# First convolution of an eight-core residual block: fourteen rows of one parity at a time instead of seven pairs of rows

### What is the reference?

```python
def _qconv(x, w):
    xq = _quant_ste(x, WL_A)
    wq = _quant_ste(w, WL_W)
    return jax.lax.conv_general_dilated(xq, wq, window_strides=(1, 1), padding=((1, 1), (1, 1)), dimension_numbers=('NCHW', 'OIHW', 'NCHW'))
...
identity = x
out = _qconv(x, w1)
out = _bn(out, gamma1, beta1)
out = jax.nn.relu(out)
out = _qconv(out, w2)
out = _bn(out, gamma2, beta2)
out = out + identity
return jax.nn.relu(out)
```

### What does the change do?

An image is still four pieces of 14 output rows, but a piece now holds the even or the odd rows of one half of the image: piece c is half c // 2, row parity c % 2. A product then has 14 rows of one column parity, 392 columns. The shared row products are made once for each half (six 392-column products in two PSUM banks of their own, `rows_psum`, with one set instead of two). The shared column products are made for pieces 0, 1 and 2 of every image (NESTED), two 392-column products each, in alternating banks of `cols_psum`, and are issued one piece before the own products of their piece. `copy_rows`, `copy_cols`, `add_cols` and `add_shared` replace the copies and additions of before in a new order on ScalarE and GpSimd. VectorE adds the rows for the next image after pieces 0 and 2 instead of 1 and 3. Of the first image, VectorE rounds rows 0 to 15 and ScalarE the rest; before, VectorE rounded all of it in three parts.

```diff
-AT_COL = (28, 0, 29, 1)
 HELD = 29
+
+
+TAP_COL = ((0, 29, 1), (28, 0, 29))
+OWN_TAPS = (((4, 0), (2, 1)), ((0, 28), (3, 29)))
...
-CP = PAIRS // CH
-CN = CP * W
-CN2 = CP * W2
-
-NESTED = [(p, c) for p in range(1, B) for c in (0, 2) if (p, c) != (B - 1, 2)]
+CP = PAIRS // 2
+CN = CP * W2
+
+NESTED = [(p, c) for p in range(B) for c in (0, 1, 2)]
...
-        cols = small(2 * 2 * CN2).rearrange("p (g r n) -> p g r n", g=2, r=2)
-
-        v12 = small(PAIRS // 2 * W2 + W2, F16).rearrange("p (h r b) -> p h r b", h=2, b=W2)
-        v12_odd = small((CP + 1) * W2, F16).rearrange("p (f r b) -> p f r b", f=2, b=W2)
+        cols = small(2 * CN).rearrange("p (g n) -> p g n", g=2)
+
+        v12 = small(3 * (CP + 1) * W2 // 2, F16).rearrange("p (c r b) -> p c r b", c=3, b=W2)
...
-        own_psum, shared_psum = (psum[:, 4 * k:4 * k + 4, :].rearrange("p (g b) (k n) -> p g (b k) n", g=2, k=2)
-                                 [:, :, :, 0:CN2] for k in range(2))
+        own_psum = psum[:, 0:4, 0:CN].rearrange("p (g k) n -> p g k n", g=2)
+        rows_psum = psum[:, 4:6, 0:CN]
+        cols_psum = psum[:, 6:8, 0:CN]
...
+        def y1_part(p, h, r):
+
+            return ring[:, slot_b(p), :].rearrange("p (r k h n) -> p r k h n", r=2, k=2, h=2)[:, r, :, h, :]
+
         def y1_chunk(g):
 
             p, c = divmod(g, CH)
-            return ring[:, slot_b(p), :].rearrange("p (x c n) -> p x c n", x=4, c=CH)[:, :, c, :]
-
-        def halves_before(p):
-
-            return 2 * (p - 1), len(FIRST) + 2 * (p - 1)
-
-        def half_free(p, h):
-
-            return (p - 1) * CH + 2 * h + 2
-
-        def odd_free(f):
-
-            p, c = NESTED[f - 2]
-            return p * CH + c + 1
+            return y1_part(p, c // 2, c % 2)
+
+        def nested(g):
+
+            return NESTED.index(divmod(g, CH)) + 1
...
+            def add_cols(p, c):
+                h, r = divmod(c, 2)
+                if p == 0:
+                    pool.wait_ge(first_ready, 1)
+                pool.wait_ge(q_ready, 2 * p + h + 1)
+                if p > 0:
+                    pool.wait_ge(cols_done, nested((p - 1) * CH + c))
+                rows = q[:, p % 2, PAIRS * h + r:PAIRS * h + r + PAIRS + 1:2, :]
+                nc.gpsimd.tensor_tensor(v12[:, c], rows[:, :, 0:W2], rows[:, :, HELD:HELD + W2],
+                                        ALU.add).then_inc(v12_ready, 1)
+
+            def add_shared(p, c):
+
+                n = nested(p * CH + c)
+                pool.wait_ge(rows_out, 2 * p + c // 2 + 1)
+                pool.wait_ge(cols_out, n)
+                nc.gpsimd.tensor_tensor(y1_part(p, c // 2, c % 2), y1_part(p, c // 2, 1),
+                                        cols[:, (n - 1) % 2:(n - 1) % 2 + 1].broadcast_to([P, 2, CN]),
                                         ALU.add).then_inc(summed, 1)
-                if c % 2 == 1 and p + 1 < B:
-                    h = c // 2
-                    pool.wait_ge(q_ready, halves_before(p + 1)[0] + h + 1)
-                    pool.wait_ge(shared_done, half_free(p + 1, h))
-                    add_cols(p + 1, h, 0, PAIRS // 2 + 1)
-                    if (p + 1, c - 1) in NESTED:
-                        add_cols_odd(p + 1, c - 1)
+
+            add_cols(0, 0)
+            add_cols(0, 1)
+            add_cols(0, 2)
+            for p in range(B):
+                add_shared(p, 0)
+                add_shared(p, 1)
+                if p + 1 < B:
+                    add_cols(p + 1, 0)
+                add_shared(p, 2)
+                if p + 1 < B:
+                    add_cols(p + 1, 1)
+                    add_cols(p + 1, 2)
...
+            def shared_rows(p, h):
+                pe.wait_ge(u_ready, 2 * p + h + 1)
+                if p + h > 0:
+                    pe.wait_ge(rows_out, 2 * p + h)
+                for k in range(2):
+                    for kx in range(3):
+                        mm = pe.matmul(rows_psum[:, k], w1_t[:, SHARED_ROW + kx, :],
+                                       u[:, h, :, TAP_COL[k][kx]:TAP_COL[k][kx] + W2], start=(kx == 0), stop=(kx == 2))
+                mm.then_inc(rows_done, 1)
+
+            def shared_cols(g):
+                p, c = divmod(g, CH)
+                if (p, c) in NESTED:
+                    n, r = nested(g), c % 2
+                    pe.wait_ge(v12_ready, n)
+                    if n > 2:
+                        pe.wait_ge(cols_out, n - 2)
+                    for k in range(2):
+                        mm = pe.matmul(cols_psum[:, (n - 1) % 2], w1_t[:, ODD_ROW * r + 5 * k + 1, :],
+                                       v12[:, c, k:k + CP, :], start=(k == 0), stop=(k == 1))
+                    mm.then_inc(cols_done, 1)
+
+            def own_bank(g, k):
+                p, c = divmod(g, CH)
+                h, r = divmod(c, 2)
+                taps = OWN_TAPS[k] if (p, c) in NESTED else tuple(enumerate(TAP_COL[k]))
+                for n, (tap, at) in enumerate(taps):
+                    for ky in range(2):
+                        first = PAIRS * h + r + 2 * ky
+                        mm = pe.matmul(own_psum[:, g % 2, k], w1_t[:, ODD_ROW * r + 5 * ky + tap, :],
+                                       q[:, p % 2, first:first + PAIRS - 1:2, at:at + W2],
+                                       start=(n == 0 and ky == 0), stop=(n == len(taps) - 1 and ky == 1))
+                return mm
...
+            own_bank(0, 1)
+            shared_rows(0, 0)
+            shared_cols(0)
+            own_bank(0, 0).then_inc(own_done, 1)
+            shared_cols(1)
+            for g in range(1, B * CH):
+                p, c = divmod(g, CH)
+                if c % 2 == 1 and g + 1 < B * CH:
+                    shared_rows(*divmod(2 * p + c // 2 + 1, 2))
+                if g + 1 < B * CH:
+                    shared_cols(g + 1)
+                pe.wait_ge(q_ready, 2 * p + c // 2 + 1)
+                if g >= 2:
+                    pe.wait_ge(combined, g - 1)
+                own_bank(g, 1)
+                own_bank(g, 0).then_inc(own_done, 1)
...
-                lo, hi = HALVES[h]
+                lo, hi = HALVES[h] if p > 0 else FIRST[1 + h]
...
+            def copy_rows(p, h):
+                act.wait_ge(rows_done, 2 * p + h + 1)
+                act.wait_ge(q_ready, 2 * p + 2)
+                if p == 0:
+                    act.wait_ge(first_ready, 1)
+                nc.scalar.copy(y1_part(p, h, 1), rows_psum).then_inc(rows_out, 1)
+
+            def copy_cols(g):
+                n = nested(g)
+                act.wait_ge(cols_done, n)
+                if n > 2:
+                    act.wait_ge(summed, n - 2)
+                nc.scalar.copy(cols[:, (n - 1) % 2], cols_psum[:, (n - 1) % 2]).then_inc(cols_out, 1)
+
+            quantize(0, 0)
+            quantize(0, 1)
+            copy_rows(0, 0)
+            copy_cols(0)
             for p in range(B):
-                for c in range(CH):
-                    g = p * CH + c
-                    act.wait_ge(rows_done, g + 1)
-                    if p == 0:
-                        act.wait_ge(first_ready, len(FIRST))
-                    nc.scalar.copy(y1_chunk(g)[:, 2:4], shared_psum[:, g % 2, 0:2])
-                    act.wait_ge(shared_done, g + 1)
-                    if g >= 2:
-                        act.wait_ge(combined, g - 1)
-                    rows = 2 if (p, c) in NESTED else 1
-                    nc.scalar.copy(cols[:, g % 2, 0:rows], shared_psum[:, g % 2, 2:2 + rows]).then_inc(shared_out, 1)
-                    if p == 0 and c == 0:
-                        quantize(1, 1)
-                    elif p > 0 and c < 2 and p + 1 < B:
-                        quantize(p + 1, c)
-                    elif p == B - 1 and c == 1:
-                        act.wait_ge(own_done, (B - 1) * CH)
-                        act.wait_ge(pivot_ready, 1)
-                        measure(0, 0)
-                    elif p == B - 1 and c == 2:
-                        measure(1, 0)
+                copy_cols(p * CH + 1)
+                if p + 1 < B:
+                    quantize(p + 1, 0)
+                copy_rows(p, 1)
+                copy_cols(p * CH + 2)
+                if p + 1 < B:
+                    quantize(p + 1, 1)
+                    copy_rows(p + 1, 0)
+                    copy_cols((p + 1) * CH)
+            act.wait_ge(own_done, (B - 1) * CH)
+            act.wait_ge(pivot_ready, 1)
+            measure(0, 0)
+            measure(1, 0)
...
+            def add_half(p, h):
+                dve.wait_ge(q_ready, 2 * p + h + 1)
+                if p > 0:
+                    dve.wait_ge(rows_done, 2 * (p - 1) + h + 1)
                 first = PAIRS * h + 1
-                nc.vector.tensor_tensor(u[:, h, lo:hi, :],
-                                        q[:, p % 2, first + 2 * lo:first + 2 * hi - 1:2, :],
-                                        q[:, p % 2, first + 1 + 2 * lo:first + 2 * hi:2, :], ALU.add).then_inc(u_ready, 1)
-
-            def add_half(p, h):
```

(128 more changed lines are left out.)

### What does the profiler show before the change?

How to read it: one execution, slowest core, us unless ns; L and a number is a source line. 1 busy time by engine, 2 the same in 40 slices (tenths; PEclk the granted TensorE clock), 3 DMA queues, 4 the chain that set the end, 5 groups by cost and what they waited for, 6 DMA issues and landing times.

```text
span 591.7 us, 10888 instructions; the slowest of 8 cores (588.7 to 591.7 us)
## 1 busy us (share of the span) xinstructions
PE 397.0 (67%) x4314; PEld 303.6 (51%) x4314; DVE 507.8 (86%) x836; ACT 277.3 (47%) x382; POOL 280.8 (47%) x268
## 2 busy tenths in 40 slices
PE   0000000000599999999999999999999998898610
PEld 0000000000268878777887877788788666565400
DVE  1199998777979999999999999999999977787475
ACT  0000000000047566675757666575766476676445
POOL 4000000000069999999999999999999500000000
PEclk9999999999999999999999999999999999999965
DMA  8999999999805999999999984000000399999998
GB/s 243 336 330 343 335 345 340 341 338 339 277 1 203 244 323 329 342 317 311 328 312 323 324 304 137 1 2 1 1 2 2 59 281 330 339 340 332 339 331 303
DMA packets 18482, 148.34 MB, mean 251 GB/s; under 512 B 2176, under 2 KB 3712, under 8 KB 8064
## 3 DMA queue, kind: packets, MB, share of 16 engines
q1 hardware_dynamic: 17568, 146.26, 74.8%
q10 hardware_dynamic: 864, 1.39, 0.9%
HBM read 113.92 MB, written 33.72 MB: 250 GB/s over the span
## 4 chain that ended last, share of the span: by engine, by line
PE 58%; DMA 22%; DVE 14%; ACT 3%; issue 1%; POOL 0%; ACTq 0%; DVEq 0%
PE psum L524 22%; PE psum L476 15%; DMA ring<-x 11%; DVE ring L711 9%; PE psum L474 8%; PE psum L558 7%; DMA ring<-y_spill 7%; DMA ring<-gamma_rows 4%; PE psum L506 4%; ACT ring L649 2%; PE psum L512 2%; PE psum L456 1%; ACT q L640 1%; DVE taps_and_x L917 1%; DVE q L777 0%
## 5 line engine op out<-in xcount | busy, mean ns | idle before, releaser
L415 POOL TENSOR_TENSOR ring<-ring 128x392 f32<-128x392 f32 (+1 forms) x128 | 183.1, 1430 | 28.8 <-ACT ring L618 25.2
L591 ACT ACTIVATE q<-ring,numbers 128x1680 uint16<-128x1680 f32 (+1 forms) x62 | 106.4, 1717 | 120.0 <-DVE numbers L754 120.0
L524 PE MATMUL psum<-q,taps_and_x 128*128 128x196 f16 x1512 | 153.6, 249 | 0.1
L396 POOL TENSOR_TENSOR ring<-q 128x420 f16<-128x420 f16 (+1 forms) x65 | 59.6, 918 | 160.9 <-DVE q L777 160.9
L524 PEld LDWEIGHTS psum<-q,taps_and_x 128*128 128x128 f16 x1512 | 132.9, 96 | 0.3 <-DVE by_image L785 0.3
L792 DVE BATCH_NORM_STATS2 ring<-ring 128x6 f32<-128x392 f32 x252 | 129.2, 551 | 0.1
L785 DVE CUSTOM_DVE_ANT_1 ring<-psum,ring 128x784 f32<-128x784 f32 x128 | 122.4, 956 | 2.6 <-POOL ring L415 2.5
L711 DVE TENSOR_REDUCE ring<-ring 128x1 f32<-128x3136 f32 x29 | 97.8, 3413 | 14.7 <-DMA ring<-x 14.7
L613 ACT COPY ring<-psum 128x392 f32<-128x392 f32 x128 | 62.2, 486 | 102.5 <-PE psum L476 99.2
L456 PE MATMUL psum<-w_t 128*128 128x384 f16 x92 | 18.8, 347 | 110.8 <-DVE ring L748 110.4
L476 PE MATMUL psum<-u,taps_and_x 128*128 128x392 f16 x256 | 85.3, 333 | 0.2 <-DVE u L766 0.2
(11 more groups left out here) (105 smaller groups left out, 309.2 us busy)
## 6 DMA issues: line engine op xcount, KB each, us to landing
ring<-x SPq DMA_DIRECT2D x46, 1568.0 KB, 35.9
y_spill<-ring SPq DMA_DIRECT2D x17, 1568.0 KB, 16.5
ring<-y_spill SPq DMA_DIRECT2D x15, 1568.0 KB, 25.2
ring<-x SPq DMA_DIRECT2D x12, 392.0 KB, 24.3
ring<-x_own SPq DMA_DIRECT2D x3, 1568.0 KB, 40.2
out<-ring SPq DMA_DIRECT2D x12, 392.0 KB, 4.7
ring<-y_spill SPq DMA_DIRECT2D x2, 784.0 KB, 8.0
ring<-w ACTq DMA_DIRECT2D x2, 576.0 KB, 21.4
```

The lines of the kernel that those rows point to most:

```text
L415: nc.gpsimd.tensor_tensor(here[:, 0:2 * rows].rearrange("p (r k) n -> p r k n", k=2), here[:, 2:4].rearrange("p (r k) n -> p r k n", r=1). ...
L524: mm = pe.matmul(bank, w1_t[:, ODD_ROW * row + 5 * k + weight, :], rows(c, row + 2 * k)[:, :, AT_COL[at_col]:AT_COL[at_col] + W2], start=( ...
L591: nc.scalar.activation(pixels(p, lo, hi), pixels_in(p, lo, hi), ACT.Identity, bias=v("raised"), scale=v("x_steps")).then_inc(q_ready, 1)
```

### How long did it take before?

| | |
|---|---|
| median of 3 timed runs | 593.14 us (592.88 to 639.24) |
| profiled execution, its own time | 593.48 us |
| its span, slowest core (3) | 591.7 us |
| TensorE matmul busy | 397.0 us (67%), 4314 instructions |
| VectorE busy | 507.8 us (86%) |
| ScalarE busy | 277.3 us (47%) |
| GpSimd busy | 280.8 us (47%) |

### Did it help?

Run time went up by 4.2%.

The changed kernel takes 618.17 us (median of 4 runs, 617.64 to 618.34) against 593.01 us before: a ratio of 1.0416, 95% interval 1.0402 to 1.0430, so 25.2 us slower. (One execution of before took 639.24 us, 8% more than the others of the same kernel, and is left out of the ratios.)

A forecast was written before the change was run, and what follows sets the result against it. TensorE was taken to set the pace, with VectorE close behind. At most half a microsecond over 31 images, 0.35 us on image 0, 0.17 on the last and about 1 at the start were summed to about -1.5: 591.5 us, range 586 to 599.

The forecast's parts named there:

- TensorE's columns cost the same: First convolution: 21,168 columns an image before and after, priced by the column, 54 x 0.174 = 9.40 us per image.
- VectorE does the same additions and counts, and being nearly full it allows no more: First convolution: VectorE, busy 217.96 of 220 us, keeps the same work and leaves no room for further gain.
- GpSimd and ScalarE lose some work, but neither is the limit: First convolution: both engines get less work, with no saving counted because neither sets the pace.
- The slower side: Row products, with one bank set, wait for ScalarE's copy: 0.4 us per image, 13 us, 606 us; slower by over 2%: 0.07.
- The start: Image 0: rounding on two engines and starting with own products should save about 1 us of TensorE's wait.
- The savings that the prediction listed: At most half a microsecond over 31 images, about 0.35 us image 0, 0.17 us last image, about 1 us start.

### Why was the prediction wrong?

The prediction was 591.5 us with a range of 586 to 599 us, and 0.90 for a time within 2%. The kernel took 618.17 us, 1.0416 times before.

**The main cause.** VectorE's addition of two rows into `u` reads two tensors from SBUF, and it does not run while a GpSimd addition issued before it is running. Undisturbed it takes 0.56 to 0.58 us; in the changed kernel it took 1.36 us in the mean, 1.63 us behind the sum of piece 2 and 1.14 us behind that of piece 0, and 50 of 52 such additions ended 0.44 us after a GpSimd instruction. GpSimd's sums had become three of 784 elements (1.88 us each) an image, from two of that size and two of half of it, and in the new order two of them start 0.66 us (piece 2) and 1.16 us (piece 0) before a row addition is issued. This closes a ring. The row products wait for the row addition; ScalarE's copies of the second half come 6.54 us after it; GpSimd's sum of piece 2 starts 1.34 us later, behind these copies, and takes 1.85 us; the next row addition ends 0.44 us after that. The sum is 10.17 us an image, against TensorE's own 9.42 us. With GpSimd's sum alone cut into two instructions of 392 elements the kernel took 594.98 us, and with the row addition alone replaced by an instruction with one SBUF input (the second row left out) 595.75 us: either gives back 22 to 23 of the 25 us. The Trainium skill, "SBUF — State Buffer", section "Who interferes with whom", states that a VectorE instruction with two SBUF inputs contends with a GpSimd instruction that reads SBUF. The traces agree, with 1.63 us for an addition that takes 0.58 us alone.

**TensorE's columns cost the same: right.** 54 products of 392 columns were put at 9.40 us an image. With GpSimd's sums cut in two, an image of the new layout takes 9.42 us, as one of the old layout did, with TensorE alone on the chain of waits. That kernel was still 2 us slower than the one before: the layout won nothing.

**"VectorE does the same additions and counts, and being nearly full it allows no more": the step that failed.** It took the busy time of VectorE as work, and so put VectorE at no cost: the same instructions, the same time. Already in the kernel before, an image's two row additions showed 1.12 and 0.84 us where 0.58 us is the work, each ending 0.44 us after a GpSimd sum (timeline of VectorE, then of GpSimd):

```profile
301.93 1.12 DVE L766 TENSOR_TENSOR u<-q 128x812 f16<-128x812 f16 x1
...
306.92 0.84 DVE L766 TENSOR_TENSOR u<-q 128x812 f16<-128x812 f16 x1
```

```profile
300.75 1.86 POOL L415 TENSOR_TENSOR ring<-ring 128x784 f32<-128x784 f32 x1
...
305.47 1.85 POOL L415 TENSOR_TENSOR ring<-ring 128x784 f32<-128x784 f32 x1
```

So 0.80 us of VectorE's 9.42 us was waiting for GpSimd, and its work was about 8.6 us. After, 10.17 less the waits of 1.05 and 0.56 us is again about 8.6 us. The work had stayed the same, as the prediction said; the time inside the instruction had not, and it cost 0.75 us an image, 23 of the 25 us. That the busy time is not work was then shown directly: with one more count an image on VectorE, half a microsecond of work, the period stayed at 10.18 us.

**"GpSimd and ScalarE lose some work, but neither is the limit": not so for GpSimd, and no help.** From 170 to 390 us GpSimd was busy for 187.63 instead of 200.75 us, but fewer images pass in that time: per image it is about 8.7 us after and 8.6 before. Over the whole program its busy time went from 280.8 to 284.1 us, some of it waiting for VectorE; ScalarE's went from 277.3 to 274.7. Neither was full, but what counted was the length of one GpSimd instruction and what was issued next to it.

**The slower side: named, with the wrong mechanism and too small.** The prediction gave 606 us for a stall at the single set of row-product banks, where row products wait for ScalarE's copy, and counted on 1 us of slack. TensorE showed no wait for that copy, which was done at 306.16 us, 2.9 us before the next row products (309.03 us). The stall of 0.75 us an image came at the row addition in front of the row products, a wait that the prediction did not name.

**The start: about 1 us to be saved, none came.** From TensorE's first product to the first own product of the second image, 166.61 to 177.53 us before is 10.9 us, and 167.03 to 178.76 us after is 11.7 us. The third piece still waits for the first sum and its combine, now until 173.53 us, where it was 172.46 us: GpSimd's first sum starts at 170.41 us, where it was 170.30, and with 784 instead of 392 elements takes 1.85 instead of 0.98 us. The savings that the prediction listed also add up to 1.5 to 2.1 us and not to 1.5, which is little against 25.

**What stays open.** Moving VectorE's row addition ahead of a count made the kernel slower still (630.45 us, the addition now issued 0.12 us behind a sum). Making one GpSimd sum of an image wait for the row addition left 617.23 us, with the other addition blocked instead. Making two sums wait gave 602.61 us. So the block follows the schedule, and these runs do not say which order would avoid it altogether. The last 0.4% between the kernel with GpSimd's sums cut in two and the kernel before was not followed up.

### What carries over to other kernels?

Busy time is not work where two engines take turns, as VectorE's row additions and GpSimd's additions did here: compare the mean of an instruction with the shortest one of the same shape, and look at what the other engine was running when the long ones were issued. Here a row addition waited for as much as was left of one GpSimd instruction, so two short sums (2 x 1.115 us) were better than one long one (1.88 us) although they cost more together. And in a ring of engines, moving one member moves the others: an expectation that keeps the rest of the timeline in place can miss, as three did here (630.45, 617.23 and 602.61 us, where 593 to 598 us was expected each time).

### What did the runs show of the hardware?

The turns are whole instructions, in order of issue, and go both ways: a row addition issued 0.66 us into a sum of 1.85 us ended 0.44 us after it, and a column addition of GpSimd issued behind that row addition took 1.27 us instead of 0.92 us. The instruction with one SBUF input and an accumulator output took 0.97 to 1.01 us, 58 times, beside the same sums. The Trainium skill, "SBUF — State Buffer", section "Who interferes with whom", also says that issue order, not the shape of the operation, decides who waits. The trace agrees: a row addition issued first, at 166.99 us, took 0.58 us and GpSimd's column addition behind it (167.04 us) 1.31 us, where a row addition that came second took 1.63 us.
